# The first layer norm's statistics: two accumulating passes on ScalarE in place of VectorE's statistics instructions

**Profile.** How to read it: one execution, slowest core, us unless ns; L and a number is a source line. 1 busy time by engine, 2 the same in 40 slices (tenths; PEclk the granted TensorE clock), 3 DMA queues, 4 the chain that set the end, 5 groups by cost and what they waited for, 6 DMA issues and landing times. The chain is left out here.

```text
span 4509.6 us, 36981 instructions
## 1 busy us (share of the span) xinstructions
PE 3828.4 (85%) x8720; PEld 1617.5 (36%) x8720; DVE 4190.0 (93%) x3437; ACT 3109.1 (69%) x6741; POOL 3576.7 (79%) x2651
## 2 busy tenths in 40 slices
PE   5678998989889898988979889798988979899766
PEld 2233433434333343433434333343433334343322
DVE  2599999999999999999999999999999999999994
ACT  3676767677686776768677676766767677676652
POOL 1487887878888888888878888888888888788793
PEclk7898999989999899999989999999999989899889
DMA  2302012130211213012121301213021121301200
GB/s 70 113 26 106 28 36 101 43 106 28 99 40 42 99 38 106 30 51 90 38 104 35 111 24 40 99 40 106 32 75 63 43 98 38 108 28 34 87 14 14
DMA packets 126153, 279.89 MB, mean 62 GB/s; under 512 B 23392, under 2 KB 23392, under 8 KB 125936
## 3 DMA queue, kind: packets, MB, share of 16 engines
q1 hardware_dynamic: 125936, 277.54, 18.5%
HBM read 242.85 MB, written 34.64 MB: 62 GB/s over the span
## 5 line engine op out<-in xcount | busy, mean ns | idle before, releaser
L501 POOL TENSOR_TENSOR bx<-u,b_all 128x1024 f32<-128x1024 f32 x1024 | 2411.0, 2358 | 633.7 <-DVE hs L1126 607.2
L1126 DVE TENSOR_TENSOR_SCAN hs<-hs,bx 128x1024 f32<-128x1024 f32 x1024 | 2343.8, 2289 | 63.1 <-ACT hs L667 48.1
L857 PE MATMUL ys<-prod,ident 128*128 128x512 f32 x3584 | 1760.6, 629 | 274.5 <-DVE prod L1103 193.6
L667 ACT ACTIVATE hs<-dt,neg_a 128x512 f32<-128x512 f32 x2048 | 1331.8, 682 | 33.1
L1103 DVE TENSOR_TENSOR prod<-hs,c_all 128x1024 f32<-128x1024 f32 x1024 | 1245.6, 1216 | 36.3 <-issue 21.5
L857 PEld LDWEIGHTS ys<-prod,ident 128*128 128x128 f32 x3584 | 687.0, 199 | 1233.5 <-issue 777.5
L663 ACT ACTIVATE states<-hs 128x2 f32<-128x2 f32 x1022 | 170.9, 167 | 915.2 <-DVE prod L1103 911.9
L817 PE MATMUL pre_bank<-xnT,w_in 128*128 128x512 f32 x1024 | 469.6, 602 | 2.1 <-ACT zs L740 2.1
L817 PE MATMUL xb<-xnT,w_in 128*128 128x512 f32 x1024 | 465.2, 597 | 3.9 <-ACT zs L740 2.1
L817 PE MATMUL post_bank<-w_out,zs 128*128 128x512 f32 x1024 | 460.5, 593 | 5.3 <-DVE post_x L992 2.9
L817 PE MATMUL pre_bank<-ffn_wT,pre_qT 128*128 128x512 f32 x512 | 305.5, 753 | 113.9 <-ACT xnT L719 112.2
(11 more groups left out here) (118 smaller groups left out, 3528.8 us busy)
## 6 DMA issues: line engine op xcount, KB each, us to landing
w_in<-in_L_attn_W_in SPq DMA_DIRECT2D x256, 256.0 KB, 2.6
b_all<-params_d SPq DMA_DIRECT2D x128, 512.0 KB, 7.2
c_all<-params_d SPq DMA_DIRECT2D x128, 512.0 KB, 7.1
pre_x<-in_L_attn_x SPq DMA_DIRECT2D x64, 256.0 KB, 2.8
skip_d<-pre_l SPq DMA_DIRECT2D x64, 256.0 KB, 2.0
post_x<-skip_d SPq DMA_DIRECT2D x64, 256.0 KB, 2.7
out_dram<-post_x SPq DMA_DIRECT2D x64, 256.0 KB, 2.1
dt_raw<-params_d SPq DMA_DIRECT2D x16, 256.0 KB, 3.5
```

Of the source, the lines that this page charges most:

```text
L501: pool.tensor_tensor(bx[:, (m + 1) % 2, :, :], u[:, k % 2, :].rearrange("p (o t) -> p o t", o=1).to_broadcast((P, 2, BT)), b_all[:, 2 * q: ...
L667: act.activation(hs[:, n % RING, h, :], dt[:, k % 2, :], ACT.Exp, scale=neg_a[:, k, 2 * q + h:2 * q + h + 1]).then_inc(decay_ready, 1)
L857: ins = pe.matmul(ys[:, :], ident[:, :], prod[:, pair % PRODS, h, :], start=i + h == 0, stop=i + h == PAIRS)
L1126: dve.tensor_tensor_scan(hs[:, m % RING, :, :].rearrange("p h t -> p (h t)"), hs[:, m % RING, :, :].rearrange("p h t -> p (h t)"), bx[:, m ...
```

**Starting point.**

| | before |
|---|---|
| time, median of 3 runs | 4510.5 us (4506.55 to 4510.67) |
| profiled execution | 4512.92 us, its span 4509.6 us |
| granted TensorE clock, mean | 0.931 of full speed |
| DVE busy | 4190.0 us (93%) |
| PE busy | 3828.4 us (85%) |
| POOL busy | 3576.7 us (79%) |
| ACT busy | 3109.1 us (69%) |
| steady block, 1120 to 1400 us | DVE 272.24, PE 247.03, POOL 233.07, ACT 201.71 of 280 us |
| ACT waits for DVE's product ahead of the states' copy | 911.9 us in 561 waits |
| DVE's scan waits for ACT's decays | 48.1 us in 58 waits |

**Task.**

```python
def _layernorm(x, axis=-1, eps=1e-05):
    m = jnp.mean(x, axis=axis, keepdims=True)
    v = jnp.var(x, axis=axis, keepdims=True)
    return (x - m) / jnp.sqrt(v + eps)

# x: (4, 2048, 512) float32
x = x + 0.5 * ffn(_layernorm(x))      # "pre":  FP6 block quantisation, x 512x512 weight, bias
x = x + mamba(_layernorm(x))          # rmsnorm, in-projection, conv, silu, scan with 16 states, gate, out-projection
x = x + 0.5 * ffn(_layernorm(x))      # "post"
```

**Patch.** For each tile of the first layer norm, `bn_stats` and `bn_aggr` leave DVE's queue. ACT reads the tile with an Identity pass that accumulates the row sums, in the slot where DVE's statistics stood, and scales the sums to the negative mean; one slot later a Square pass with that mean as bias accumulates the sums of squares, and the logarithm takes its scale 1/512 from there. Both passes write their unused elementwise output to `pre.q`, so the first one waits for the transposes of the tile before it. DVE's semaphore counts two steps per tile fewer, ACT's two more.

```diff
-STATS, MOMENTS, ABSMAX, RSCALE = range(1, 5)
+ABSMAX, RSCALE = range(1, 3)
...
-PRE_MEAN, PRE_LN, PRE_ROOT, PRE_SHIFT = range(1, 5)
+PRE_TOTAL, PRE_MEAN, PRE_SQUARES, PRE_LN, PRE_ROOT, PRE_SHIFT = range(1, 7)
...
+            def pre_total(t, x):
+
+                base = t * PRE_SHIFT
+                wait(act, pre.trans, t)
+                act.activation(pre.q[:, :], x[:, :], ACT.Identity, accum_out=pre.total[:, :]).then_inc(pre.act, 1)
+                act.wait_ge(pre.act, base + PRE_TOTAL)
+                act.activation(pre.minus_mean[:, :], pre.total[:, :], ACT.Copy, scale=-1.0 / DM).then_inc(pre.act, 1)
+
+            def pre_squares(t, x):
+
+                act.wait_ge(pre.act, t * PRE_SHIFT + PRE_MEAN)
+                act.activation(pre.q[:, :], x[:, :], ACT.Square, bias=pre.minus_mean[:, :],
+                               accum_out=pre.squares[:, :]).then_inc(pre.act, 1)
+
             def pre_norm(t):
 
                 base = t * PRE_SHIFT
-                act.wait_ge(pre.dve, t * PRE_DVE + MOMENTS)
-                act.activation(pre.minus_mean[:, :], pre.mv[:, 0:1], ACT.Copy, scale=-1.0).then_inc(pre.act, 1)
-                act.activation(pre.ln_var[:, :], pre.mv[:, 1:2], ACT.Ln, bias=ln_eps[:, :]).then_inc(pre.act, 1)
+                act.wait_ge(pre.act, base + PRE_SQUARES)
+                act.activation(pre.ln_var[:, :], pre.squares[:, :], ACT.Ln, scale=1.0 / DM, bias=ln_eps[:, :])\
+                    .then_inc(pre.act, 1)
...
             def pre_part(nb, par, m):
+                j = tile_starting(m, X_STATS, PRE_STEP)
+                if j is not None:
+                    act.wait_ge(x_loaded[j % 2], (nb * (TILES // 2) + j // 2 + 1) * 16)
+                    pre_total(nb * TILES + j, pre.x[j % 2])
                 j = tile_starting(m, X_RSTD, PRE_STEP)
                 if j is not None:
+                    pre_squares(nb * TILES + j, pre.x[j % 2])
                     pre_norm(nb * TILES + j)
...
-            def moments(f, x, base):
-                dve.bn_stats(f.stats[:, :], x[:, :]).then_inc(f.dve, 1)
-                yield
-                wait(dve, f.dve, base + STATS)
-                dve.bn_aggr(f.mv[:, :], f.stats[:, :]).then_inc(f.dve, 1)
-                yield
-
...
             def pre_steps(nb, par, m):
 
-                j = tile_starting(m, X_STATS, PRE_STEP)
-                if j is not None:
-                    base = (nb * TILES + j) * PRE_DVE
-                    tile_of_buffer = nb * (TILES // 2) + j // 2
-                    dve.wait_ge(x_loaded[j % 2], (tile_of_buffer + 1) * 16)
-                    wait(dve, pre.dve, base)
-                    yield from moments(pre, pre.x[j % 2], base)
```

More of the change, by code:

```diff
@@ L96, with __init__ @@
 class Ffn:
-    def __init__(self, sb, sem, name, own_q, two_pass):
+    def __init__(self, sb, sem, name, own_q):
         f32 = mybir.dt.float32
@@ L105, in __init__ @@
         self.qT = sb(f"{name}_qT", [P, KM, P], f32)
[L106 to L111, removed]
+        self.total = sb(f"{name}_total", [P, 1], f32)
+        self.squares = sb(f"{name}_squares", [P, 1], f32)
         self.minus_mean = sb(f"{name}_minus_mean", [P, 1], f32)
@@ L199, in build @@
         tails = sb("tails", [P, B_SZ, CH, DCONV - 1])
-        pre, post = Ffn(sb, sem, "pre", own_q=True, two_pass=False), Ffn(sb, sem, "post", own_q=False, two_pass=True)
+        pre, post = Ffn(sb, sem, "pre", own_q=True), Ffn(sb, sem, "post", own_q=False)
         mid = SecondNorm(sb, sem, x=w_in[1][:, :, :].rearrange("p k c -> p (k c)"), xn=conv_in[:, DCONV - 1:])
```

**Effect.** About level: a run takes 0.44% more time than it did.

The changed kernel takes 4529.29 us (median of 5 runs, 4526.07 to 4529.85) against 4509.64 us before (median of 5 runs, of which the table before the change had the first three): 19.65 us slower, ratio 1.0044 with a 95% interval of 1.0031 to 1.0056. The forecast was 4503 us with a range of 4482 to 4526, so the time lies on the other side of "no change" and just outside the range. The profiled execution took 4529.85 us, its span is 4528.1 us.

The account below looks back on a forecast made before the run. VectorE was taken as the bound. Each block gains 2.55 us and loses 1.82, about 0.7 net, 11 us over 15 blocks; the first block returns about 4 us: 4503 us, range 4482 to 4526.

Parts of the forecast that it names:

- the third tile: Slot 1 of each block: ScalarE keeps some slack there, so VectorE's 0.85 us was expected to be won.
- The removal: VectorE's queue loses 672 ns of statistics and 179 ns of aggregation: 0.85 us per tile, at most 51 us over 60 tiles.
- the fourth tile: Slot 8 of each block: ScalarE works without a wait, so its 1.82 us delay the decays and the removed 0.85 buy nothing.
- The first two tiles: Slots 51 and 58 of each block: VectorE's 0.85 us was expected to be won at each.
- The added cost on ScalarE: Two accumulating passes per tile, priced by the second layer norm's pass (722 ns plus 186 ns): 1.82 us.
- The preparation ahead of the first scan: First block, four tiles: the longer serial chain, 1.82 for 0.85 us, returns about 4 us of the gain.
- The rival in the prediction: Third tile overruns too: a block gains 1.7 and loses 3.64 us, about 4540 us; chance of slower 0.21.

**Why the prediction was wrong.**

A block's scan runs in 64 slots, and the statistics of the four tiles of a block stood in slots 51, 58, 1 and 8. The main cause: the two passes stand in ScalarE's queue ahead of the evacuation and the copies that TensorE waits for, and TensorE hands the lateness on to VectorE. With exactly the same instructions, but the passes and the norm's small steps behind those copies, the kernel took 4498.74 us against 4513.56 us before, so it is faster by 0.33% where the change as made is slower by 0.44% (4529.29 against 4509.64 us). This order is worth about 34 us (14.8 + 19.65).

- The step that failed is the third tile. The prediction took VectorE as the bound there: around it ScalarE "also keeps some slack, so there I expect VectorE's 0.85 us to be won". It gave no row for that slack, and asked only whether the decays would be late, which they are not. But the copies of the transposed second norm stand in the same slots. ScalarE had only 0.59 us of waiting ahead of them (sixth block), and they start 0.95 us later, TensorE's feed-forward product behind them too, the sums behind that. There are four buffers of products, so VectorE's product of slot 4 must wait for those sums: 2.64 us where it had waited 1.37 (mean of 14 blocks). Slot 4 became 1.36 us longer, mean of 12 blocks. With the third tile alone on ScalarE the kernel took 4522.58 us against 4510.54 us: 12.0 us lost where the prediction had 13 us to win (15 x 0.85).
- The removal has no worth of its own at the third tile. With the statistics left out on both engines the kernel took 4497.55 us, only 13.0 us less than before: the third tile's 0.52 us came back as a longer wait in slot 4. At the fourth tile, where the prediction gave the removal no worth, the scan of slot 9 waited 0.44 us for decays at once, and 0.13 us were won.
- The first two tiles were right in kind and too high in size. VectorE does bound their slots, which became 0.66 and 0.76 us shorter. But with these two tiles alone on ScalarE the kernel took 4499.26 us against 4510.54 us, 11.3 us less, where 25.5 us were forecast (15 x 2 x 0.85).
- The term of the removal was mis-sized. 672 + 179 ns are durations; neighbouring VectorE instructions overlap at their ends, and VectorE's busy time fell by 41.5 us over 64 tiles, 0.65 us each and not 0.85. In the first two tiles this took 0.28 us a block off the forecast gain, about 4 us in all (0.19 and 0.09 us short of 0.85 in slots 51 and 58).
- The fourth tile was forecast in sign and partly in kind, but too high in size. A loss of 1.82 us a block was named, 27 us in all, from the decays alone. With that tile alone on ScalarE the kernel took 4527.55 us, 17.0 us more, or about 1.1 us a block over 15 blocks. The scans of slots 9, 11 and 13 wait 0.44, 0.95 and 1.72 us for decays (only the last did before, 0.99); another 1.17 us in slot 19 come by TensorE's late transposes, and 1.2 us are given back in later slots, where waits for GpSimd and others shrink. The forecast had neither of the two. The forecast's errors at the first two tiles (14 us too fast) and at the fourth (10 us too slow) nearly cancel, so that the whole miss of 26 us is about the third tile's error of 25 us; that is in part luck.
- The added cost on ScalarE was right as a bound: 1.82 us by the durations of the nearest pass, 94.2 us more busy time over 64 tiles in the trace, which is 1.47 us each.
- The preparation ahead of the first scan was forecast to return 4 us. The first scan starts 5.9 us later, and the first block wins 3.9 us of it back.
- The rival in the prediction had the right tile and nearly its consequence (the third tile overruns too, 4540 us), but took it for an overrun like the fourth tile's, that is for late decays. The place to look was TensorE's wait for the copies, which the page before already showed among its longer ones: 112.2 us of the feed-forward product's idle time (busy us, mean ns, idle before it and what ended it).

```profile
L817 PE MATMUL pre_bank<-ffn_wT,pre_qT 128*128 128x512 f32 x512 | 305.5, 753 | 113.9 <-ACT xnT L719 112.2
```

The Trainium skill, in "Perfetto Trace Analysis", section "Optimizing Scalar/DVE Operations", says that with a saturated VectorE it may make sense to move work to ScalarE. In the same place it speaks of a ScalarE that isn't saturated but causes bubbles on other engines. This case shows such bubbles: VectorE at 93% and ScalarE at 69% did not make the move pay, because ScalarE's results were needed at a fixed place. Behind that place, with the norm's small steps moved too, the kernel was 0.33% faster than before; how much of that the move itself won is open.

**What to carry to other kernels.**

Before work goes into the queue of a half-idle engine, list what stands behind it in the same stretch and who waits for that, over two engines if need be (here copies on ScalarE, a product on TensorE, sums, a ring of four buffers, VectorE). An engine with 30% idle time can still hold up another at a fixed spot in each block; try to put the new work behind the last thing that others wait for. And price a removal by the distance from start to start of neighbouring instructions, not by the sum of durations, and only where a trace shows that this engine, and not one of its buffers, ends last.

**What the runs showed of the hardware that was not expected.**

TensorE's feed-forward product of eight matmuls takes 3.60 us where TensorE was busy before it (at 1579.21 us of the kernel before) and 5.21 us after an idle wait of 3.40 us (at 1522.43 us). Mean granted clock of those stretches, from the windows view (busy time and count of each engine, then clock, DMA share and GB/s):

```profile
1522.40:1527.60 5.20, 5.17 (x9) 2.38 (x10) 5.17 (x4) 4.20 (x8) 4.25 (x4) 0.70 0.00 0
...
1579.00:1583.00 4.00, 4.00 (x13) 1.94 (x12) 3.66 (x3) 3.01 (x6) 3.83 (x3) 1.00 0.00 0
```

In the changed kernel the product behind the longer wait of 4.80 us ran at a mean of 0.57 and took 6.45 us, that is, most of it at the lower of the two levels (1.2 and 2.4 GHz):

```profile
1562.30:1568.70 6.40, 6.40 (x9) 2.80 (x10) 5.25 (x5) 6.22 (x16) 4.66 (x4) 0.57 0.01 3
```

At the fourth tile the late copies so came with a slower product: in the mean of 14 blocks it took 6.28 us behind waits of 4.81 us, where it took 5.28 us behind 3.40 us before. That the longer wait made it slower is not shown. Three of these blocks had the same wait and a product of 5.1 to 5.4 us, and at the third tile the late product was no slower (5.70 us against 5.91). TensorE's product behind the copies also varies from block to block with the same start: with the statistics left out it took 5.2, 6.0 or 6.5 us, always from 12.26 us after the block's first scan, at mean clocks of 0.71, 0.61 and 0.56. Since slot 4 ends with it, part of the difference between executions may come from there; how much was not measured.
